# Attention maxima read over two banks, their rows sent by DMA, keys weighed in pairs, o turned after the maxima

**Profiler page.** The page is one execution under the profiler, slowest core; times in us unless marked ns, Lnnn a source line. Parts: engine busy times, 40 slices in busy tenths (PEclk is TensorE's granted clock), DMA queues, the critical chain, the costliest instruction groups (busy, mean ns, idle before and its releaser), DMA issues.

```text
span 192.7 us, 5052 instructions; the slowest of 8 cores (190.7 to 192.7 us)
## 1 busy us (share of the span) xinstructions
PE 174.1 (90%) x1462; PEld 99.0 (51%) x1464; DVE 156.8 (81%) x375; ACT 145.0 (75%) x321; POOL 86.7 (45%) x157
## 2 busy tenths in 40 slices
PE   6789999999999989998897998799999999999992
PEld 2245223333333423333231333369999888889981
DVE  1858888998999998999999982838896997579994
ACT  3137545998888998988686997989885979885960
POOL 7580010111478788777664887701043430043630
PEclk9969999999999999999999999999999999999999
DMA  5702913336999300000000000024000001700011
GB/s 121 213 0 67 273 50 105 95 100 166 255 286 332 116 0 0 3 0 9 0 0 3 0 0 3 3 59 163 0 3 3 0 0 22 203 2 3 0 31 27
DMA packets 9516, 13.09 MB, mean 68 GB/s; under 512 B 752, under 2 KB 5520, under 8 KB 9488
## 3 DMA queue, kind: packets, MB, share of 16 engines
q1 hardware_dynamic: 9488, 12.77, 22.9%
HBM read 10.72 MB, written 2.05 MB: 66 GB/s over the span
## 4 chain that ended last, share of the span: by engine, by line
PE 57%; issue 14%; DVE 13%; POOL 7%; ACT 4%; DMA 2%; POOLq 1%; DVEq 1%; ACTq 0%
PE bank L1113 10%; PE bank L1077 9%; PE bank L1168 4%; PE bank L1091 4%; PE bank L1176 4%; PE bank L1175 4%; PE bank L1235 4%; PE bank L1237 3%; PE bank L1238 3%; PE bank L1021 3%; PE bank L1127 2%; DMA x_res<-x 2%; DVE hid_low L940 2%; DVE halfmax L755 2%; PE bank L1055 2%
## 5 line engine op out<-in xcount | busy, mean ns | idle before, releaser
L755 DVE TENSOR_REDUCE halfmax<-bank 128x1 f32<-128x512 f32 x128 | 82.2, 682 | 8.3 <-PE bank L1077 7.8
L615 ACT ACTIVATE probs<-bank 128x512 f32<-128x512 f32 x128 | 69.1, 601 | 11.1 <-PE bank L1091 9.8
L940 DVE TENSOR_TENSOR hid_low<-hid,hid_high 128x256 fp32r<-128x256 f32 (+1 forms) x68 | 35.7, 547 | 11.2 <-ACT hid_high L640 10.3
L1113 PE MATMUL bank<-probs,vst 128*32 128x256 f32 x512 | 39.4, 389 | 2.0 <-ACT o_sb L585 1.7
L636 ACT ACTIVATE hid<-bank,given 128x256 f32<-128x256 f32 (+1 forms) x68 | 31.9, 518 | 6.7 <-PE bank L1176 6.7
L1077 PE MATMUL bank<-ks,qs 64*128 64x512 bf16 x128 | 31.5, 386 | 1.7 <-DVE halfmax L755 1.6
L1091 PE MATMUL bank<-qs,ks 64*128 64x256 bf16 x256 | 30.0, 270 | 0.6 <-ACT probs L615 0.5
L501 POOL TENSOR_TENSOR acc<-acc,gated 128x256 f32<-128x256 f32 (+1 forms) x11 | 11.3, 1030 | 29.2 <-DVE gated L959 29.2
L640 ACT CAST hid_high<-hid 128x256 fp32r<-128x256 f32 (+1 forms) x55 | 23.6, 465 | 0.0
L1077 PEld LDWEIGHTS bank<-ks,qs 64*128 64x128 bf16 x128 | 9.0, 92 | 26.2 <-issue 12.8
L1235 PE MATMUL bank<-hid_high,w_high 128*128 128x256 f32 (+1 forms) x68 | 21.1, 310 | 0.7 <-DVE hid_low L940 0.7
(11 more groups left out here) (133 smaller groups left out, 252.2 us busy)
## 6 DMA issues: line engine op xcount, KB each, us to landing
w_raw<-w SPq DMA_DIRECT2D x20, 256.0 KB, 7.1
gate_in<-gates_scr SPq DMA_DIRECT2D x2, 640.0 KB, 5.0
ks<-k_scr SPq DMA_DIRECT2D x12, 96.0 KB
picks_in<-picks SPq DMA_DIRECT2D x1, 768.0 KB, 7.4
gate_in<-gates_scr SPq DMA_DIRECT2D x2, 384.0 KB, 4.8
k_scr<-k_parts SPq DMA_DIRECT2D x1, 576.0 KB, 3.9
qs<-q_scr SPq DMA_DIRECT2D x12, 48.0 KB
x_res<-x SPq DMA_DIRECT2D x2, 256.0 KB, 3.5
```

The lines of the kernel that those rows point to most:

```text
L615: A(probs[:, u % PROBS_RING, 2 * d + a, :], exp_bank(m)[:, :], ACT.Exp, scale=SCALE).then_inc(exp_done, 1)
L755: V.tensor_reduce(halfmax[:, u % 2, at:at + 1], max_ring[n % 3][:, :], AX.X, ALU.max).then_inc(half_done, 1)
L940: V.tensor_tensor(hid_low[:, n % 2, k, 0:size], hid[:, n % 2, k, 0:size], hid_high[:, n % 2, k, 0:size].bitcast(F32), ALU.subtract).then_i ...
L1113: last = mm(o_ps[VCOLS * h:VCOLS * (h + 1), 0:QUERIES], vst[:, c, head, :], probs[:, u % PROBS_RING, c // 2 * 2 + a, at], start=(c == 0), ...
```

**Starting point.**

| | before |
|---|---|
| time, median of 3 runs | 196.82 us (195.79 to 197.24) |
| span of the profiled execution, slowest core | 192.7 us (cores 190.7 to 192.7) |
| TensorE matmul busy | 174.1 us, 90% |
| VectorE busy | 156.8 us, 81% |
| ScalarE busy | 145.0 us, 75% |
| GpSimd busy | 86.7 us, 45% |
| chain that ended last | PE 57%, issue 14%, DVE 13%, POOL 7% |
| busy from 60 to 100 us, of 40 us (PE, DVE, ACT, POOL) | 36.0, 37.0, 34.4, 29.6 us |

**Computes.**

```python
x = x + attention(layernorm(x))      # 16 heads of 8 columns, 1024 keys in each of 4 batches, softmax(q k^T / sqrt(8))
u = layernorm(x)
experts = lambda x, g, W1, b1, W2, b2: gelu(rmsnorm(x, g) @ W1 + b1) @ W2 + b2       # 128 -> 512 -> 128
h_s = experts(u, shared).sum(over 2 shared experts)
scores = sigmoid(u @ centroids)                                                     # 8 routed experts
top, i = top_k(scores, 2)
h_r = sum((top / scores.sum()) * experts(u, routed)[i])
x = x + u + h_s + h_r                # all 10 experts are computed for every token
```

**Modification.**

- The two heads of a step share a slot of two banks; one reduction reads both, 64 reductions of 1,024 columns in place of 128 of 512. There are two such slots; `o_ps` takes the eighth bank and `misc` is the same bank.
- A query tile takes every second query, so that a token's two maxima are neighbours. GpSimd combines the halves, splits them into two parts in place of three, and four DMAs for each unit write them as rows of the stack, in place of TensorE's matmuls and ScalarE's copies.
- Two key tiles are weighed every second step.
- Quads 0 to 6 of o are turned after the maxima, in their slots; the second layer norm, the routing and the gates of the first group move behind that, and gates reach memory untransposed, element by element.
- Query and key stacks are one array with one load for each head, spread among the row DMAs; five experts' weights are fetched at the start.

```diff
+            def send_rows(eng, u, heads=(0, 1)):
+            g, p = divmod(u, PAIRS)
+            for part in range(MAX_PARTS):
+                eng.wait_ge(split_done, MAX_PARTS * u + part + 1)
+                for a in heads:
+                    row = SIDE * a + part
+                    eng.dma_start(stacks[row:row + 1, p, g * QUERIES:(g + 1) * QUERIES], mparts[:, u % MAX_RING, part, a, :]
+                                  ).then_inc(rows_in[u % MAX_RING], 16)
...
+            for u in range(1, UNITS):
+                send_rows(sp, u)
+                if u < 3:
+                    load_stacks(2 * u + 2)
+                    load_stacks(2 * u + 3)
+                elif u < 3 + EXPERTS - FETCHED_EARLY:
+                    fetch(FETCHED_EARLY + u - 3)
...
             def split_max(u):
...
+                pool.wait_ge(slot_read, STEPS * (u + 1))
...
+                for a in range(2):
+                    for t in range(GTILES):
+                        last = G.tensor_scalar(whole[:, a, t:t + 1], halves[0][:, a, t:t + 1], halves[1][:, a, t:t + 1], 1.0,
+                                               ALU.min, ALU.mult)
+                last.then_inc(split_step, 1)
+                pool.wait_ge(split_step, u + 1)
+                G.tensor_scalar(parts[0], whole, 1.0, 1.0, ALU.mult, ALU.mult).then_inc(split_done, 1)
+                pool.wait_ge(split_done, MAX_PARTS * u + 1)
+                G.tensor_tensor(parts[1], whole, parts[0], ALU.subtract).then_inc(split_done, 1)
...
             def maxima(n):
...
+                held(V.tensor_reduce(halfmax[:, u % MAX_RING, :, tile, of_keys], slots[n % SLOTS][:, :, :], AX.X, ALU.max, negate=True),
+                     s1_full, n + 1).then_inc(slot_read, 1)
...
+                for a in range(2):
+                    rows = slice(SIDE * a, SIDE * (a + 1))
+                    ins = mm(slots[n % SLOTS][:, a, :], qs[rows, p, g * QUERIES + tile:(g + 1) * QUERIES:GTILES],
+                             ks[rows, p, of_keys * HALF:(of_keys + 1) * HALF], start=True, stop=True)
+                    if a == 0:
+                        held(ins, slot_read, n - SLOTS + 1)
+                ins.then_inc(s1_full, 1)
...
                 if d == 0:
-                    pe.wait_ge(bias_set, 2 * (u + 1))
+                    pe.wait_ge(rows_in[u % MAX_RING], 16 * 2 * MAX_PARTS * (u // MAX_RING + 1))
...
+            for s in range(STEPS * UNITS):
+                if s + LEAD < STEPS * UNITS:
+                    scores(s + LEAD)
+                elif s in TURNED_AT:
+                    turned_item(TURNED_AT[s])
+                shifted(s)
+                if s in WEIGHED_AT:
+                    weigh(WEIGHED_AT[s])
...
+            pe.wait_ge(slot_read, ROWS_ITEM - SLOTS + 1)
+            turn_rows(0, slots[ROWS_ITEM % SLOTS][:, 0, :]).then_inc(s1_full, 1)
+            pe.wait_ge(slot_read, ROWS_ITEM + 1)
+            route_rows(0, slots[ROUTE_ITEM % SLOTS][:, 0, :]).then_inc(s1_full, 1)
+            up(0)
+            weigh(PAIRS_OF_TILES * QUADS - 1)
```

More of the change, by code:

```diff
@@ L54 @@
 LEAD = 7
-ROWS_AT, FIRST_ROWS_AT = 2, 11
-WEIGH_AT = STEPS + 1
+SLOTS = 2
 PROBS_RING = 3
+MAX_RING = 3
+MAX_PARTS = 2
 VCOLS = P // HEADS
-LATE = CHUNKS * (UNITS - 2) + 4
 LAST_STEP = STEPS * UNITS - 1
+WEIGH_FROM = STEPS + 1
+PAIRS_OF_TILES = TILES // 2
+WEIGHED_AT = {WEIGH_FROM + 2 * i: i for i in range(PAIRS_OF_TILES * QUADS - 3)}
+WEIGHED_AT.update({LAST_STEP - 1: PAIRS_OF_TILES * QUADS - 3, LAST_STEP: PAIRS_OF_TILES * QUADS - 2})
+TURN_ITEMS = {STEPS * UNITS: (0, 1), STEPS * UNITS + 1: (2, 3), STEPS * UNITS + 2: (4, 5), STEPS * UNITS + 3: (6,)}
+ROWS_ITEM, ROUTE_ITEM = STEPS * UNITS + 4, STEPS * UNITS + 5
+TURNED_AT = {LAST_STEP - LEAD + 1: STEPS * UNITS, LAST_STEP - LEAD + 2: STEPS * UNITS + 1,
+             LAST_STEP - LEAD + 3: STEPS * UNITS + 2, LAST_STEP - 2: STEPS * UNITS + 3}
+COPY_O_BEHIND = 2 * STEPS + STEPS
 PARTS = 3
@@ L248, in transformer_block @@
         hid_high = sb("hid_high", [P, 2, HCH, SHARE], F32R, at=probs_at + 2 * HCH * SHARE * 4)
-        gate_in = sb("gate_in", [P, E_ROUTED, SHARE], F32, at=qs_at)
+        gate_in = sb("gate_in", [P, E_ROUTED, SHARE], F32, at=stacks_at)
         column = lambda name, i=0: given[:, COLUMNS[name].start + i:COLUMNS[name].start + i + 1]
         matrix = lambda name: given[:, COLUMNS[name]]
[L255 to L260, removed]
+        slots = [ctx.enter_context(nc.psum_tensor(f"slot{i}", [P, 2, HALF], F32)) for i in range(SLOTS)]
+        ring = [ctx.enter_context(nc.psum_tensor(f"ring{i}", [P, HALF], F32)) for i in range(3)]
+        o_ps = ctx.enter_context(nc.psum_tensor("o_ps", [P, HALF], F32))
+        misc = o_ps
+        bank = [slots[0][:, 0, :], slots[0][:, 1, :], slots[1][:, 0, :], slots[1][:, 1, :], *(r[:, :] for r in ring)]
+        q_place, k_places, v_places = bank[2], (bank[3], bank[4]), (bank[5], bank[6])
+        build_places = (o_ps, bank[3], bank[4], o_ps, bank[4], bank[5])
         up_ps, y_ps = bank[0:4], bank[4:7]
@@ L298, in transformer_block @@
         s1_full = sem("s1_full")
-        half_done = sem("half_done")
-        max_done = sem("max_done")
+        slot_read = sem("slot_read")
         split_step = sem("split_step")
         split_done = sem("split_done")
-        mrows_full = sem("mrows_full")
-        mparts_zeroed = sem("mparts_zeroed")
-        bias_set = sem("bias_set")
+        rows_in = [sem(f"rows_in{i}") for i in range(MAX_RING)]
         s2_full = sem("s2_full")
@@ L366, in _, with fetch, store @@
             sp.dma_start(picks_in[:, :, :, :, :], picks).then_inc(picks_here, 16)
+            def fetch(e):
+                sp.dma_start(w1_raw[:, e, :], w1[:, e, :]).then_inc(w_in[e], 16)
+                sp.dma_start(w2_raw[:, e, :, :], w2[:, e, :, :]).then_inc(w_in[e], 16)
+            for e in range(FETCHED_EARLY):
+                fetch(e)
             rows = slice(BUILT * 2 * DH, P)
-            def store(scr, parts, places, out):
-                n = scr.shape[-1]
+            def store(cols, parts, places, out):
+                n = cols.stop - cols.start
                 for part, at in enumerate(places):
@@ L385, in _, with load_stacks @@
             sp.wait_ge(k_out, 16 * PARTS)
[L386 to L394, removed]
+            def load_stacks(p):
+                for a, row in enumerate(STACK_AT):
+                    head = (2 * p + a) * DH
+                    sp.dma_start(stacks[row:row + STACK, p, :], scr[:, head:head + DH, :]).then_inc(stack_in[p - BUILT], 16)
+            load_stacks(2)
+            load_stacks(3)
+            send_rows(sp, 0, (1,))
+            for u in range(1, UNITS):
[5 more added lines that the diff above has]
+                    fetch(FETCHED_EARLY + u - 3)
             for g in range(GROUPS):
-                sp.wait_ge(gT_ready, g + 1)
-                sp.dma_start(gates_scr[g, :, :], gT[:, g, :]).then_inc(gates_out, 16)
+                sp.wait_ge(gates_ready, g + 1)
+                with nc.allow_non_contiguous_dma(reason="a gate of each token"):
+                    sp.dma_start(gates_scr[g, :, :].rearrange("r p -> p r"), gates[:, g, :, :].rearrange("p e t -> p (e t)")
+                                 ).then_inc(gates_out, 16)
                 sp.wait_ge(gates_out, 16 * (g + 1))
@@ L421, in _ @@
             G.memset(ident[:], 0.0).then_inc(zeroed, 1)
[L422 to L426, removed]
+            pool.wait_ge(zeroed, 1)
+            G.affine_select(out=ident[:], in_=ident[:], compare_op=ALU.not_equal, fill=1.0, base=0,
+                            pattern=[[-1, P]], channel_multiplier=1).then_inc(ident_ready, 1)
             G.memset(zeros[:], 0.0).then_inc(zeros_set, 1)
@@ new lines, in split_max @@
+                after(pool, rows_in[u % MAX_RING], 16 * 2 * MAX_PARTS * (u // MAX_RING))
+                halves = [halfmax[:, u % MAX_RING, :, :, half] for half in range(T // HALF)]
+                parts = [mparts[:, u % MAX_RING, part, :, :] for part in range(MAX_PARTS)]
+                whole = negmax[:, u % MAX_RING, :, :]
+                for a in range(2):
+                    for t in range(GTILES):
+                        last = G.tensor_scalar(whole[:, a, t:t + 1], halves[0][:, a, t:t + 1], halves[1][:, a, t:t + 1], 1.0,
+                                               ALU.min, ALU.mult)
@@ L486, in _ @@
+                last.then_inc(split_step, 1)
[3 more added lines that the diff above has]
+                G.tensor_tensor(parts[1], whole, parts[0], ALU.subtract).then_inc(split_done, 1)
             pool.wait_ge(consts_in, 16)
-            for u in range(2, UNITS):
+            for n in range(W_BEFORE):
+                split_w(n)
@@ L488, in _ @@
+            for u in range(UNITS):
                 split_max(u)
[L489 to L492, removed]
+                for n in range(W_BEFORE + W_EACH * u, min(W_BEFORE + W_EACH * (u + 1), W_STEPS * EXPERTS)):
+                    split_w(n)
+            for n in range(W_BEFORE + W_EACH * UNITS, W_STEPS * EXPERTS):
```

(172 more changed lines are left out.)

372 lines of the change are left out of this document (124 added, 248 removed).

**After the run.** New time over old: 1.245, so slower.

| | before | after |
|---|---|---|
| time, median | 196.47 us (195.79 to 197.24) | 245.01 us (242.66 to 246.72) |
| ratio, 95% interval | | 1.245 (1.233 to 1.256) |
| span of the profiled execution | 192.7 us | 244.4 us |
| start to first exponential | 31.7 us | 33.6 us |
| first to last exponential (starts) | 92.4 us | 112.8 us |

The change made the kernel 48.5 us slower. Of the 51.7 us by which the profiled span grew, 1.9 lie ahead of the exponentials, 20.4 among them, 0.7 at the seam and 28.7 in the expert stage, whose matmuls were hardly touched. Some executions of every kernel here run a few per cent longer, at a lower granted clock on some cores; the ratios are taken over the others.

A forecast was written before the change was run, and what follows sets the result against it. The prediction held that no single engine sets the pace: VectorE, ScalarE and TensorE share it, and the change loosens all three. 196.8 - 10 (64 shorter steps) + 4 (3 before the experts, 1 for gates) gave about 190.8 us, range 184.0 to 199.0.

The forecast's parts named there:

- 1 us more for gates worked among the first passes: Expert stage: working the gates among the first expert passes was estimated to give back 1 us.
- the rival: Attention: latency from last reduction to shifted scores, 6.3 us against four steps, about 206 us; slower by over 1%: 0.20.
- 1.6 us on GpSimd: Attention, between a unit's last reduction and its shifted scores: six GpSimd operations of 0.21 us, with waits about 1.6 us.
- small rows landing in 2 us give 1.2 us, which hides: Attention: rows of maxima landing nearer 2 than 3.5 us allow a least step of 1.2 us, so the latency hides.
- four steps of lead: Attention: a chain of 6.3 us set against four steps, so a step could not fall below 1.57 us.
- step of 1.32 us: Attention: a step was put at about 1.32 us, against 1.48 us before.
- The reduction of 1,024 columns: Attention, VectorE: one reduction of 1,024 columns estimated at 1.22 us, where one of 512 took 0.680.
- the saving of 10 us over 64 steps: Attention: with the step at about 1.32 us, 64 steps save about 10 us.
- 3 us for the first group's norm, rows and scores: Between last maxima and first expert pass: a long dependent chain TensorE waits for, estimated to give back 3 us.

**Why the prediction was wrong.**

**The main cause of the outcome.** The forecast was 190.8 us and faster; measured were 245.0 us, against 196.5 before. Two transfers that carry next to no data hold the kernel up: the store of the gates, value by value, and the rows of maxima that go into the stack by DMA. With the gates stored in rows of 512 bytes again, and nothing else undone, the kernel took 221.5 us, 23.5 us less; with the maxima 9 steps ahead in place of 7, and nothing else changed, 221.2 us, 23.8 us less; with both, 201.1 us. Together these are 44.0 of the 48.5 us lost.

**The gates: the term was mis-sized.** The prediction put "1 us more for gates worked among the first passes" and priced nothing for their store, though the change sends them to memory untransposed, element by element. 2,048 pieces of 4 bytes took 18.5 and 18.9 us, and the load of the gates can only start behind them. Put alone into the kernel before, this store cost 16.4 us. The Trainium skill (DMA: Bandwidth & Descriptors, section "Why small descriptors are slow (HBM only)") says that small pieces cost where memory is an end of the transfer, and not between places on the chip. The traces agree in direction: of a row of maxima, 128 pieces of 4 bytes within the chip, the last piece started 0.6 us ahead of the last completion; of the gates, 16 times as many pieces to memory, 12.8 us ahead of it. No run here sent as many pieces within the chip.

**The rows of maxima: named as the rival, and wrongly let go.** The prediction saw the latency as the strongest way to a slower kernel, with 1.6 us on GpSimd and 1.2 us for the reduction, and put it aside: "small rows landing in 2 us give 1.2 us, which hides". The landing was 2.1 us and GpSimd 1.75 us, both near the forecast. What failed is the count of the links: four transfers are issued by one engine, one after the other, and the 1.8 us for three of them lie ahead of the last. That made the chain 7.0 us, and a step (a quarter of a unit of two heads) 1.76 us in place of the forecast 1.32. Two more idle issues for each unit brought the kernel with the gates stored in rows from 221.5 to 235.6 us, which shows that issues stand in the chain. A further part was not in the sum at all: behind many of the waits TensorE's granted clock is down, so that 16 weighing matmuls took 1.81 to 1.94 us in place of 1.07. With the maxima 9 steps ahead the clock of the attention stage rose from 0.85 to 0.98, and the same matmuls were busy 75.6 us in place of 89.4.

**A rule that came out by luck.** The prediction divided the chain by four steps of lead to get the least step. For the chain of 7.0 us this gives 1.75 us, next to the 1.76 measured, but not for that reason: only every second unit waits. A pair of units takes the chain and then four steps, 7.0 + 7.1 us where the clock was down. Where it stayed up with the same waits, a pair took 12.8 us, 1.60 us a step, which the prediction's division would not allow.

**What was right.** The prediction's step of 1.32 us: where no wait falls, two steps took 2.62 us, and with the maxima 9 steps ahead and the gates stored in rows 24 steps with three copies of o took 32.7 us, 1.36 us each, against 1.48 before. The reduction of 1,024 columns was forecast at 1.22 us and took 1.222. Yet the saving of 10 us over 64 steps wasn't reached even there: the exponentials took 90.8 us in place of 92.4 on the slowest core (87.4 to 90.8 over the cores, before 92.4 to 92.6). By 60 us that kernel had made 33 exponentials (36 to 40 on its other cores) and the kernel before 42. The first units' rows wait in SyncE's list behind the loads of the stacks (four issues, 3.0 us, between two units' rows), and 10 weight operations of GpSimd run ahead of the first maxima; that these are the cause was not tested.

**The seam.** The prediction gave 3 us for the first group's norm, rows and scores, which no longer hide among the units; the seam cost 0.7 us more (1.7 to 2.4 us from the last exponential to the first expert matmul). In the trace the norm is worked while TensorE still weighs.

**What stays open.** With both edits the time is 4.6 us above the kernel before, and of the 6.2 us between the profiled spans 5.0 lie in the expert stage, where with both edits the clock stood at 0.81 for 26 us and in the profiled execution of the kernel before at 1.00. Other executions of the kernel before had lower clocks too (cores of 0.94 to 0.99 at 195.9 to 197.3 us), so it isn't even shown that this part is the change's. What lowers the clock there was not tested.

**What to carry to other kernels.**

Price a transfer by its pieces and its issues, not by its bytes: 8 KB in pieces of 4 bytes to memory took 18.5 us and in rows of 512 bytes 2.4 us, and each issue adds about 0.6 us where several stand one after the other on one engine. When a result goes over a transfer, add up the whole loop (last producer, helper engine, every issue, landing, and the steps that follow until the next producer) and compare it with the steps of the same stretch; a lead that is free to lengthen, as here from 7 to 9, cost nothing and was worth 24 us. And price a wait on TensorE at more than its length: per pair of units the waits cost about 1.9 us and the lower clock behind them 1.3.

**What the runs showed of the hardware.**

- One queue issue of a row of 128 pieces of 4 bytes kept SyncE for 0.47 to 0.60 us as a rule (two of the idle ones took 1.18 and 1.46), one of a stack load for 0.69 to 0.75 us. The 0.5 KB of a row landed in 2.1 us (median), which is less than any large load of the page before showed.
- A store of 2,048 pieces of 4 bytes to memory completed 12.8 us after its last piece had started (162.18 and 174.94 us); the pieces themselves started within 3.2 us.
- Behind waits of 1.5 to 3.1 us TensorE's granted clock was often at the lower of its levels for a time: 16 matmuls of 1.94 us in place of 1.07 us. Behind others of the same kind it stayed at 1.00.
- From 170 to 180 us, all eight cores of the kernel with gates stored in rows and maxima 9 steps ahead showed a granted clock of 0.81, neither half nor full, in a stretch in which TensorE was 100% busy. The Trainium skill (TensorE: Matmul & The Clock Gate, part 1) tells of a current limit that holds a die at 13/16 of the clock, which is 0.8125; the trace agrees in the level. The kernel before ran nearly the same expert stage at 1.00 in its profiled execution, and no run here shows what sets the two apart.
